# A fused decoder layer: all experts for all tokens, or sparse tiles of rows scattered by expert

## What was changed

Each token's row of 256 latent values, its number and its weight for one expert are scattered to a table in memory that has a region of 2,048 rows for every expert. GpSimd does it, 128 rows by an indirect DMA, 8 of them for each block of 128 tokens. The table of 65,792 rows of 1,040 bytes is first filled with blank rows during the attention stage. The routed stage becomes 96 tiles of 256 rows, enough for every distribution of the tokens. A small map computed on the chip says which expert and which rows a tile takes; SyncE reads the two numbers into registers and loads weights and rows by register address. The weight is multiplied in after the second matmul, and GpSimd adds the result's rows to two sums in memory by token, with an accumulating indirect DMA. The output stage loads both sums, adds and transposes them. In the routing stage the squares move from GpSimd to VectorE, the latent rows come out with the tokens on the partitions, and the loop over the batches is written out.

```diff
+TOK, CW, ROW = 256, 257, 260
+REGION, SLOTS, TILES = 2048, 256, 96
+YROWS = 2048 + 2 * P
...
+                    if G == 0:
+                        sp.wait_ge(blank_ok, 5)
+                        sp.dma_start(scr.xs[B * H * 8 * P:].rearrange("(p r) f -> p (r f)", p=32), blank[0:32]).then_inc(blank_st, 16)
+                    sp.dma_start(scr.xs[G * 8 * P:(G + 1) * 8 * P].rearrange("(p r) f -> p (r f)", p=P), blank[:])\
+                        .then_inc(blank_st, 16)
...
+            for b in range(B):
+                q = b % 2
+                pool.wait_ge(f_hi, b * LT + LT)
+                pool.iota(xr[:, q, :, TOK].bitcast(I32), [[P, ST]], base=b * T, channel_multiplier=1).then_inc(tail_ok, 1)
+                tails += 1
+                pool.wait_ge(slot_ok, b + 1)
+                for k in range(TOPK):
+                    for s in range(ST):
+                        if b or k:
+                            pool.wait_ge(row_st[s], 16 * (b * TOPK + k))
+                        pool.tensor_copy(xr[:, q, s, CW:CW + 1], cw8[:, q, s, k:k + 1]).then_inc(tail_ok, 1)
+                        tails += 1
+                        pool.wait_ge(tail_ok, tails)
+                        pool.indirect_dma_start(scr.xs, bass.IndirectOffsetOnAxis(sidx[:, q, s, k:k + 1], 0),
+                                                xr[:, q, s], None).then_inc(row_st[s], 16)
...
+            def latent(g_):
+                for i in range(LT):
+                    pe.wait_ge(d_ok, g_ * ST + 2)
+                    for s in range(2 * i, 2 * i + 2):
+                        c = slice(s * P, s * P + P)
+                        last = split_matmuls(pe, dn[i % 2][:, s % 2 * L:s % 2 * L + L],
+                                             [(xt[:, HI, k, c], xt[:, LO, k, c]) for k in range(KT)],
+                                             [(g.fc1_t[:, HI, k], g.fc1_t[:, LO, k]) for k in range(KT)])
+                    last.then_inc(f_ps, 1)
...
+            def body(t, first, last):
+                e = sp.value_load(table[0:1, bass.ds(t.j, 1)], min_val=0, max_val=E - 1)
+                row = sp.value_load(table[0:1, bass.ds(t.j + TILES, 1)], min_val=0, max_val=E * REGION)
+                if t.j >= 4:
+                    sp.wait_ge(wt_ps, 2 * t.j - 6)
                 for m, w in ((0, w1), (1, w2)):
+                    sp.dma_start(w_nat[:, t.q, m], w[bass.ds(e, 1)].rearrange("o (a p) c -> p (o a) c", p=P))\
+                        .then_inc(w_in[t.q], 16)
+                if t.j >= 4:
+                    sp.wait_ge(y_out, 2 * t.j - 2)
+                    sp.wait_ge(y_st[t.r], 32 * (t.j // 2 - 1))
+                sp.dma_start(x_nat[:, t.q], scr.xs[bass.ds(row, SLOTS)].rearrange("(c p) f -> p c f", p=P))\
+                    .then_inc(x_in[t.q], 16)
...
+            def up(t):
+                pe.wait_ge(w_lo, 2 * t.j + 3)
+                pe.wait_ge(x_lo, t.j + 2)
+                pe.wait_ge(h_ok, t.j + 1)
+                for i in range(IT):
+                    last = split_matmuls(pe, zps[t.r][:, i * SLOTS:i * SLOTS + SLOTS],
...
+            def down(t):
+                pe.wait_ge(hl_ok, t.j + 3)
+                pe.wait_ge(w_lo, 2 * t.j + 4)
+                pe.wait_ge(y_out, 2 * t.j + 2)
+                for c in range(C):
+                    last = split_matmuls(pe, yps[t.r][:, c * L:c * L + L],
...
+            def body(t, first, last):
+                if not last:
+                    turn(t.next())
+                up(t)
+                if not first:
+                    down(t.last())
...
+            def body(t, first, last):
+                if not last:
+                    w_high(t.next(), 0)
+                    x_high(t.next())
+                relu(t)
+                if not last:
+                    w_high(t.next(), 1)
+                h_high(t)
                 if not first:
+                    rows_out(t.last())
...
+            def body(t, first, last):
+                if not last:
+                    w_low(t.next(), 0)
+                    x_low(t.next())
+                square(t)
+                h_low(t)
+                if not last:
+                    w_low(t.next(), 1)
...
+            def body(t, first, last):
+                pool.wait_ge(x_in[t.q], t.n * 16 + 16)
+                pool.wait_ge(y_out, 2 * t.j + 6)
+                for c in range(C):
+                    pool.indirect_dma_start(scr.ya[t.r], bass.IndirectOffsetOnAxis(x_nat[:, t.q, c, TOK:TOK + 1].bitcast(U32), 0),
+                                            y_s[:, t.r, c], None, compute_op=ALU.add).then_inc(y_st[t.r], 16)
...
+                    pool.tensor_tensor(ya[:, b, 0, c], ya[:, b, 0, c], ya[:, b, 1, c], ALU.add).then_inc(s_ok, 1)
```

More of the change, by code:

```diff
@@ L944, in _ @@
             pool.sem_inc(m_add, HB)
+            pool.memset(blank[:], 0.0).then_inc(blank_ok, 1)
+            for q in range(4):
+                pool.wait_ge(blank_ok, q + 1)
+                rows = blank[q * 32:q * 32 + 32].rearrange("p (r f) -> p r f", f=ROW)[:, :, TOK].bitcast(I32)
+                pool.iota(rows, [[1, 8]], base=2048, channel_multiplier=8).then_inc(blank_ok, 1)
+            pool.wait_ge(blank_ok, 5)
             def dbu(u, k):
@@ L1017, in gate_route_shared @@
         winv = sb("winv", [P, ST])
-        cw_t = sb("cw_t", [E, T])
-        lgt = cw_t
+        lgt = sb("lgt", [E, T])
+        before = sb("before", [P, P])
+        ones = sb("ones", [P, P])
+        first = sb("first", [P, E])
+        first_i = sb("first_i", [P, E], I32)
+        zero = sb("zero", [P, YROWS * L // P // 4])
+        mk = sb("mk", [P, ST, E])
+        key = sb("key", [P, ST, E])
+        own = sb("own", [P, ST, TOPK, E])
+        slot8 = sb("slot8", [P, ST, TOPK])
+        cw8 = sb("cw8", [P, 2, ST, TOPK])
+        sidx = sb("sidx", [P, 2, ST, TOPK], U32)
+        xr = sb("xr", [P, 2, ST, ROW])
+        mc = g.mc
         tp = [ps("tp0"), ps("tp1")]
-        lg, ct = ps("lg"), ps("ct")
+        lg, pos = ps("lg"), ps("pos")
         up = [ps("up0"), ps("up1")]
@@ L1144, in root, with latent @@
                 act.activation(sc[:, 1], sc[:, 0], ACT.Sqrt).then_inc(done, 1)
-            def latent_high(g_, i):
+            def latent(g_, i):
                 act.wait_ge(f_ps, g_ * LT + i + 1)
-                act.copy(g.xl[:, HI, i, bass.ds(g_ * T, T)], dn[i % 2][:]).then_inc(f_hi, 1)
+                if g_ >= 2:
+                    for s in range(2 * i, 2 * i + 2):
+                        act.wait_ge(row_st[s], 16 * (g_ - 1) * TOPK)
+                act.copy(xr[:, g_ % 2, 2 * i:2 * i + 2, 0:L], dn[i % 2][:].rearrange("p (s l) -> p s l", l=L)).then_inc(f_hi, 1)
             def relu(g_, j):
@@ L1200, in body @@
                             root(var2, std2, f + 1)
+                        if j == FC1_AT and f is None:
+                            for i in range(LT):
+                                latent(g_, i)
                     high(g_, SJ - 1)
-                    for i in range(LT):
-                        latent_high(g_, i)
+                    if f is not None:
+                        for i in range(LT):
+                            latent(g_, i)
                 else:
@@ L1222, in _, with square, low @@
             dve.sem_inc(d_ok, 2)
-            dve.sem_inc(f_lo, 2)
+            dve.sem_inc(h_lo, 4)
             dve.wait_ge(c_in, 16)
-            dve.wait_ge(low1, 1)
+            dve.wait_ge(low1, 3)
+            dve.memset(mc[:, 0], 0.0).then_inc(low0, 1)
+            dve.wait_ge(low0, 4)
+            def square(g_, j):
+                dve.wait_ge(r_ok, g_ * SJ + j + 1 + 2)
+                dve.tensor_tensor(hr[:, j % 4], hr[:, j % 4], hr[:, j % 4], ALU.mult).then_inc(h_ok, 1)
+            def low(g_, j):
+                dve.wait_ge(h_hi, g_ * SJ + j + 1)
+                dve.tensor_tensor(s_t[:, LO, j], hr[:, j % 4], s_t[:, HI, j].bitcast(F32), ALU.subtract).then_inc(h_lo, 1)
             def weight_low(n):
@@ L1302, in body @@
-                if g_ is not None:
+                        x_low(f, k)
                     add_shared(g_, 0)
-                    router(g_, m)
+                else:
+                    for j in range(SJ):
+                        for phase in range(3):
+                            next(route, None)
+                        square(g_, j)
+                        if j:
+                            low(g_, j - 1)
+                    low(g_, SJ - 1)
+                for phase in route:
+                    pass
@@ new lines, in places @@
+            def places(g_):
+                pe.wait_ge(mk_ok, g_ + 1)
+                pe.matmul(pos[:, 0:ST * E], before[:], mk[:].rearrange("p s e -> p (s e)"), start=True, stop=False)
+                pe.matmul(pos[:, 0:ST * E], ones[:], mc[:, 0:ST].rearrange("p s e -> p (s e)"), start=False, stop=True)\
+                    .then_inc(pos_ps, 1)
+            def body(g_, f):
+                pe.wait_ge(xt_lo, g_ * KT + KT + 2)
+                pe.wait_ge(sc_ok, g_ + 1)
```

(258 more changed lines are left out.)

378 lines of the change are left out of this document (176 added, 202 removed).

## The program it belongs to

```python
def _L0_ffn_ref(hidden_states, gate_w, gate_bias, fc1_w, fc2_w, w1, w2, shared_up_w, shared_down_w):
    H, LAT, INTER, E, G, TOPK_G, TOP_K = (512, 256, 256, 32, 4, 2, 8)
    ...
    cw = jnp.zeros((T, E), jnp.float32).at[jnp.arange(T)[:, None], topi].add(wsel)
    x_lat = x @ fc1_w.T
    h = relu2(jnp.einsum('tl,eil->eti', x_lat, w1))
    h = h * cw.T[:, :, None]
    y_lat = jnp.einsum('eti,eli->tl', h, w2)
    routed = y_lat @ fc2_w.T
    shared = relu2(x @ shared_up_w.T) @ shared_down_w.T
    return (shared + routed).reshape(orig_shape)
```

## Baseline

| | |
|---|---|
| median of 3 runs | 2319.56 us (2316.2 to 2320.17) |
| profiled execution, its time and span | 2322.13 us, 2320.4 us |
| TensorE busy | 2078.1 us (90%) |
| VectorE busy | 1558.5 us (67%) |
| ScalarE busy | 1272.8 us (55%) |
| GpSimd busy | 1158.1 us (50%) |
| DMA | 296.99 MB, mean 128 GB/s |
| HBM read, written | 234.09 MB, 62.39 MB |

### One profiled run, no edit

How to read it: one execution, slowest core, us unless ns; L and a number is a source line. 1 busy time by engine, 2 the same in 40 slices (tenths; PEclk the granted TensorE clock), 3 DMA queues, 4 the chain that set the end, 5 groups by cost and what they waited for, 6 DMA issues and landing times. The chain is left out here.

```text
span 2320.4 us, 31867 instructions
## 1 busy us (share of the span) xinstructions
PE 2078.1 (90%) x9028; PEld 1553.6 (67%) x9028; DVE 1558.5 (67%) x2670; ACT 1272.8 (55%) x2368; POOL 1158.1 (50%) x893
## 2 busy tenths in 40 slices
PE   5754299999999999999994999989999999999998
PEld 3322166666666667666663777768888878888886
DVE  4887588878887888888876555145555555555554
ACT  3443288867787787777763333234444444444442
POOL 1544387758775877577740333334444444444441
PEclk8766599999999999999997999999999999999999
DMA  8664653354335433433226221132333323233223
GB/s 272 235 236 177 230 191 129 108 175 173 134 110 172 176 127 114 165 128 122 91 73 219 76 86 55 38 106 89 90 91 90 90 73 91 90 90 90 89 83 145
DMA packets 135864, 296.99 MB, mean 128 GB/s; under 512 B 12352, under 2 KB 67648, under 8 KB 131344
## 3 DMA queue, kind: packets, MB, share of 16 engines
q1 hardware_dynamic: 135824, 296.52, 37.6%
HBM read 234.09 MB, written 62.39 MB: 128 GB/s over the span
## 5 line engine op out<-in xcount | busy, mean ns | idle before, releaser
L1630 POOL TENSOR_TENSOR rc<-rt,cwb 128x512 f32<-128x512 f32 x256 | 333.2, 1301 | 467.3 <-ACT rt L1608 464.5
L954 POOL TENSOR_TENSOR hb<-mam_s,bcs 128x512 f32<-128x512 f32 x256 | 329.3, 1286 | 211.0 <-DMA bcs<-s_bc 149.7
L962 POOL TENSOR_TENSOR mam_s<-mam_s,hb 128x512 f32<-128x512 f32 x256 | 328.6, 1284 | 88.8 <-DVE hb L916 64.8
L1643 DVE TENSOR_TENSOR hf<-rc,rt 128x512 f32<-128x512 f32 x256 | 178.9, 699 | 265.2 <-POOL rc L1630 265.2
L911 DVE TENSOR_TENSOR_SCAN hps<-hps,hb 128x512 f32<-128x512 f32 x256 | 310.3, 1212 | 28.7 <-POOL hb L954 28.4
L1608 ACT ACTIVATE rt<-z 128x512 f32<-128x512 f32 x256 | 152.8, 597 | 296.8 <-PE z L37 249.8
L763 PE MATMUL ops<-pt_s,v_s 128*128 128x512 f32 x512 | 270.2, 609 | 15.5 <-DVE o_s L895 15.2
L887 DVE TENSOR_REDUCE nmax<-sps 128x1 f32<-128x512 f32 x256 | 176.9, 691 | 106.5 <-PE sps L37 101.5
L826 ACT ACTIVATE p_s<-sps,nmax 128x512 f32<-128x512 f32 x256 | 175.7, 686 | 125.9 <-DVE nmax L887 124.4
L851 ACT ACTIVATE hps<-mam_s,a_neg 128x512 f32<-128x512 f32 x256 | 177.2, 692 | 84.9 <-DVE hb L916 60.5
L1590 ACT CAST h_s<-hf 128x512 fp32r<-128x512 f32 x256 | 159.0, 621 | 111.2 <-DVE hf L1643 107.2
(11 more groups left out here) (244 smaller groups left out, 4494.0 us busy)
## 6 DMA issues: line engine op xcount, KB each, us to landing
wq_s<-s_wq SPq DMA_DIRECT2D x64, 512.0 KB, 3.3
bcs<-s_bc SPq DMA_DIRECT2D x64, 512.0 KB, 3.6
wo_s<-s_wo SPq DMA_DIRECT2D x32, 1024.0 KB, 5.7
w_nat<-in_L_ffn_w SPq DMA_DIRECT2D x128, 256.0 KB, 4.6
cwb<-s_cw SPq DMA_DIRECT2D x64, 512.0 KB, 4.5
s_wo<-wo_sp SPq DMA_DIRECT2D x4, 2048.0 KB, 6.6
s_xk<-xk SPq DMA_DIRECT2D x4, 2048.0 KB, 7.6
s_mam<-mam SPq DMA_DIRECT2D x16, 512.0 KB, 3.3
```

The source lines that it names most:

```text
L954: pool.tensor_tensor(hb[:, k % HB], mam_s[:, DTU, k % KT], bcs[:, n % 2, 0], ALU.mult).then_inc(m_dbu, 1)
L962: pool.tensor_tensor(y, y, hb[:, k % HB], ALU.add).then_inc(m_add, 1)
L1630: pool.tensor_tensor(rc[:, n % 2], rt[:, n % 2], cwb[:, q, c * T:c * T + T], ALU.mult).then_inc(c_ok, 1)
L1643: dve.tensor_tensor(hf[:, n], rc[:, n % 2], rt[:, n % 2], ALU.mult).then_inc(h_ok, 1)
```

## A guess before measuring

The loop through scatter and row load was taken to bound the routed stage at 6.6 us a tile: 634 us against 763, a gain of 129. After costs given back, net 64 us less: 2255 us, between 2115 and 2410.

## Timing with the edit

Slower: a run takes 6.0% more time than it did.

The changed kernel takes 2458.81 us (2457.17 to 2462.14) against 2319.6 us: a ratio of 1.0605, 95% interval 1.0587 to 1.0624, so 139 us slower. The profiled execution has a span of 2460.4 us.

What follows compares the result with a forecast made beforehand.

Steps and rivals of the forecast that it cites:

- The step that failed: Routed stage, loop through the scatter: scatter and load 3.3 to 4.6 us each from issue to landing; 6.3 to 7.6 us a tile.
- The rest of the loop: Routed stage, over two tiles: down matmuls 2.2 us, row copies 0.6, transposes 1.05, up matmuls 2.2, besides scatter and load.
- The longer of two loops: Routed stage: rows' load waits for the scatter four tiles earlier; 6.3 to 7.6 us a tile, taken as 6.6.
- The shorter one: Routed stage: relu, square, copy, two subtractions 3.3 us; with four transposes and the up matmuls 6.0 us.
- TensorE's work: Routed stage, each tile: 24 matmuls over 256 columns at 0.18 us and 12 transposes, 5.9 us of TensorE.
- What is given back: Costs outside the tiles: last batch's scatters 35 us, blanking 10, latent matmuls, tile map and output 20, against a gain of 129.
- the blanking: Attention stage: filling the 68 MB table with blank rows costs an estimated 10 us.
- The 35 us forecast there: End of routing stage: last batch's scatters, some 60 us against 24 us of matmuls left, expose 35 us.
- the tile map: Part of 20 us given back, together with narrower latent matmuls and the output's extra sum and transposes.
- The way named to the other side: Routing stage: scatter holds GpSimd 3 us, 128 take 384 us against four batches' 235; kernel near 2400 us; slower given 0.35.

## Afterwards

### Why the prediction was wrong

Forecast was 64 us faster, 2255 us, at most 2410; measured is 139 us slower.

- **Main cause.** The load of a tile's rows goes into the buffer of the tile four earlier and waits until that tile's results have been scattered and have landed. That made two tiles 17.1 us long, so a tile 8.43 us in the mean and the 96 tiles 800.6 us, 40 us more than the 760.2 us of the dense stage. With eight row buffers instead of four and nothing else of the computation changed, a tile took 6.07 us and the kernel 2233.58 us: 3.7% faster than before, where the change as made is 6.05% slower. The buffer's depth thus decides the sign of this change.
- **The step that failed** is the price of the scatter in that loop. The prediction saw the loop, but priced it at 6.3 to 7.6 us a tile and then took 6.6, which is 13.2 us for two tiles. It gave a tile's scatter 3.3 to 4.6 us from issue to landing, the price of a plain load or store issued by SyncE. From the result's copy to the load that waits it was 7.0 us in the median (6.35 to 9.0): 0.75 us to start, two scatters of 1.54 us one after the other on GpSimd with 0.3 us between, and 2.75 us to land. The load itself, 2.8 us to the rows' use, was below the bound taken. The rest of the loop, transposes, matmuls and the result's copies, was priced at 6.05 us and took 7.3.
- **The clock was left out.** TensorE waiting 256.1 us for rows got a granted clock of 0.82, with up matmuls 0.21 instead of 0.12 us apart after the long gaps, and those stand in the same loop. With eight buffers it was 1.00. So the wait lengthened what came behind it: from the rows' use to the end of the result's copy it took 7.7 us in the turns with a long gap and 6.9 us in the others (medians), so the clock is the smaller part of the miss. No run changed the clock alone.
- **The value was taken low.** The longer of two loops sets the pace; the prediction had one of 6.0 us and one whose own range was 6.3 to 7.6, and took 6.6 without a reason for the low end. The shorter one came out right: with the rows' load out of the way a tile took 6.07 us, set by a chain of matmuls, copies and subtractions. Its sum was right in part by luck. It gave the up matmuls 2.2 us, which took 1.5, and counted Relu and square, which ran beside the 1.45 us of down matmuls; it left out those and ScalarE's copy of the next weight, which stands ahead of the squares' copy.
- **TensorE's work was priced too high**, at 0.18 us for a matmul over 256 columns and 5.9 us a tile. At the upper clock level they start 0.12 us apart, and with eight buffers TensorE was busy for 403.32 of 560 us, 4.4 us of each 6.07. TensorE's busy time didn't set the pace. Its matmuls stand in both loops, though, and there the price was offset by what was left out: in the loop through the scatter, ScalarE's copies of a weight and of the squares ahead of the result's copy, and the lower clock.
- **What is given back** was forecast at 65 us and came to 99.6. The stretch in which the table is blanked under attention grew by 9.4 us against 10; no run isolates the blanking. Between the routing stage and the first tile 41.8 us were lost. The 35 us forecast there for the last batch's scatters were near: with only one of the routing stage's eight scatters for each block of tokens kept, TensorE's idle time there fell from 30.3 to 3.8 us and the loss by 28.4; the rest, the tile map in it, was not taken apart. The end of the kernel cost 23.2 us more; in the trace the loads of the sums begin at 2419.1 us, after the last scatter's record ends at 2412.4. Missed were the 25 us by which three batches of the routing stage got slower: TensorE idles some 6.5 us in each while VectorE prepares the scatter ahead of emptying a PSUM bank, and then runs at half pace for some 5 us. With one scatter of eight the batches were as slow (67.8 against 68.2 us), so it is not the scatters' traffic. That the order of VectorE's work is the cause is read from the waits; no run changed it.
- **The way named to the other side**, a scatter that holds GpSimd for 3 us, didn't happen: it held it for 0.98 us in the routing stage and for 1.54 us with adding. GpSimd was busy for 288.71 of 800 us among the tiles. What its scatters cost was their place in the loop; with results written instead of added a tile took 6.99 us with four row buffers, and with eight it made no difference (2233.31 against 2233.58 us).

### What to carry to other kernels

When a change turns a stream of independent loads into load, compute, scatter and free, add up the whole loop from the buffer's release back to its next use, divide by the tiles in it, and compare that with the engines' work: here four more row buffers, 8.3 KB a partition, took it off the path. If a buffer is held only for a few bytes that a late reader needs (token numbers here), more buffers take the late reader out of the loop; a copy of those bytes might do the same, but was not tried. And look at the order of work on the engine that empties PSUM by who waits for it: here work for a scatter came ahead of it. Whether putting it behind gains was not tried either.

### What the hardware showed that was not expected

- An indirect scatter of 128 rows takes GpSimd 0.96 to 0.98 us written plainly and 1.54 us when added in memory. From the end of its record to the issue of the load that waits for its landing it took 1.65 us plain and 2.75 us with adding, the medians of 92 turns each. The Trainium skill (DMA: Bandwidth & Descriptors, section "Anatomy of one DMA — SWDGE (gpsimd) path") gives about 2.0 us of fixed cost, most of it the wait for the write's confirmation; the 128 KB of a scatter would then take an estimated 2.3 us by that page. From the record's start to the load's issue it was 2.6 us plain, which comes near, and 4.3 us with adding, which exceeds it.
- A gap of 4.86 us on TensorE was followed by up matmuls at nearly half pace (0.21 instead of 0.12 us, granted clock 0.50) for most of the twelve, while those after a gap of 0.80 us ran at full pace (1.00).
